# Attention with group norm on eight cores: the last score products over 65 rows, residuals and final tile rearranged

## The diff under test

From step 118 on, the second product of the scores runs over 65 rows in place of 48: the 17 rows more multiply zeros of `qk2` (set early by GpSimd; row 64 of the last half's tokens is zeroed by VectorE after the last row maxima). From step 116 on VectorE makes three of four residuals of p in place of one of two. The second half's last transposition (`last_turn(1)`) moves ahead of the first half's last shares. The last output tile is computed whole at the end in two banks, 256 tokens each, and added and stored in two parts. PROJ's three products with ones become one, whose three columns VectorE adds.

```diff
@@ -131,6 +131,8 @@

     def low_by_dve(g):

+        if g >= STEPS - FIRST + 2:
+            return g % 4 != 0
         return g % 2 == 1 and (g // 2 % 8 != KEYS_PAIR or g >= STEPS - HS)

     def lows_before(g):
@@ -188,6 +190,7 @@
         w_sum = sb("w_sum", [P, 3 + CT], F32)
         ones = sb("ones", [P, P], F32)
         w_exp = sb("w_exp", [P, 4], I32)
+        proj_sum = sb("proj_sum", [P, 1], F32)
         w_down = sb("w_down", [P, 4], F32)
         w_up = sb("w_up", [P, 4], F32)
         w_pair = sb("w_pair", [P, 1], F32)
@@ -250,6 +253,9 @@
         last_ps = [[score_ps[0], score_ps[1], o_ps[0][:]], [score_ps[2], score_ps[3], o_ps[1][:]]]

         LAST_SCORES = {(0, 0): STEPS - 4, (0, 1): STEPS - 4, (1, 0): STEPS - 2, (1, 1): STEPS - 2}
+
+
+        FINAL_PARTS, FINAL_BANKS = (slice(0, HALF // 2), slice(HALF // 2, HALF)), (last_ps[NH - 1][CT - 1], sm_ps[0][:])

         def aux_bank(n):
             kind, i = BANK_OF[n]
@@ -309,17 +315,18 @@
         on_ready = sem("on_ready")
         ohi_ready = sem("ohi_ready")
         olo_ready = sem("olo_ready")
+        zero_row_ready = sem("zero_row_ready")
         last_turned = sem("last_turned")
         ot_hi_ready = sem("ot_hi_ready")
         ot_lo_ready = sem("ot_lo_ready")
         last_full = sem("last_full")
         last_done = sem("last_done")

-        CONSTS = 4 + 1 + 2 * HEADS
+        CONSTS = 4 + 1 + 2 * HEADS + 1

         def rows_ready(u):

-            return 4 + 1 + 2 * (u + 1)
+            return 4 + 1 + 2 * (u + 1) + (u == HEADS - 1)

         def tokens(half):
             return slice(half * HALF, (half + 1) * HALF)
@@ -342,6 +349,11 @@

         def row_bank(n):
             return (o_ps[(n + 1) % 2][:] if row_with_values(n) else sm_ps[0][:])[0:QT, 0:P]
+
+        def whole_rows(g):
+
+
+            return g >= STEPS - FIRST + 4

         def v_heads(i):

@@ -402,10 +414,14 @@
             for n in range(rows_sent, HALVES):
                 row(n)
             for half in range(NH):
-                for t in range(CT):
+                for t in range(CT - (half == NH - 1)):
                     sp.wait_ge(last_done, CT * half + t + 1)
                     sp.dma_start(out[:, t, tokens(half)], x_res[:, t, tokens(half)]).then_inc(out_done, 16)
-            sp.wait_ge(out_done, 16 * NH * CT)
+            for part, c in enumerate(FINAL_PARTS):
+                tk = slice((NH - 1) * HALF + c.start, (NH - 1) * HALF + c.stop)
+                sp.wait_ge(last_done, NH * CT + part)
+                sp.dma_start(out[:, CT - 1, tk], x_res[:, CT - 1, tk]).then_inc(out_done, 16)
+            sp.wait_ge(out_done, 16 * (NH * CT - 1 + len(FINAL_PARTS)))


         @block.tensor
@@ -504,8 +520,7 @@
                                                       for w, h in ((wqkv_hi, h_hi), (wqkv_lo, h_hi), (wqkv_hi, h_lo))])
                 elif kind == "proj":
                     pe.wait_ge(wsum_done, PROJ + CT)
-                    for t in range(CT):
-                        mm = nc.tensor.matmul(bank[:, 0:1], ones[:], w_sum[:, PROJ + t:PROJ + t + 1], start=(t == 0), stop=(t == CT - 1))
+                    mm = nc.tensor.matmul(bank[:, 0:CT], ones[:], w_sum[:, PROJ:PROJ + CT], start=True, stop=True)
                 else:

                     t, src = i // 2, (o_hi, o_lo)[i % 2]
@@ -579,7 +594,10 @@

                 u, i = divmod(g, HS)
                 half, mt = divmod(i, NT)
-                nc.tensor.matmul(score_ps[g % SCORES], kx[u][0:D, mt * P:mt * P + P], qk2[u][0:D, tokens(half)], start=False, stop=True)\
+                if whole_rows(g):
+                    pe.wait_ge(zero_row_ready, 1)
+                rows = UP + 1 if whole_rows(g) else D
+                nc.tensor.matmul(score_ps[g % SCORES], kx[u][0:rows, mt * P:mt * P + P], qk2[u][0:rows, tokens(half)], start=False, stop=True)\
                     .then_inc(score_full, 1)

             def values(g):
@@ -608,6 +626,10 @@
                 n = HALVES - NH + half
                 if half == 0:
                     pe.wait_ge(sm_free, STEPS // 2)
+                else:
+
+                    pe.wait_ge(ot_hi_ready, half)
+                    pe.wait_ge(ot_lo_ready, half)
                 for part in (HI, LO):
                     pe.wait_ge((ohi_ready, olo_ready)[part], n + 1)
                     for q in range(QT):
@@ -630,16 +652,30 @@
                         nc.tensor.matmul(last_ps[half][t], w[:, k, o], ot[:, part, k, tokens(half)],
                                          start=(k == 0 and n == 0), stop=False, skip_group_check=True)

-            def last_shares(half):
-
-                for t in range(CT):
+            def last_shares(half, tiles):
+
+                for t in tiles:
                     o = slice(t * P, t * P + P)
                     for n, (w, part) in enumerate(PROJ_TERMS):
                         if t == 0 and n == 0:
+
                             pe.wait_ge(ot_hi_ready, half + 1)
                             pe.wait_ge(ot_lo_ready, half + 1)
                         mm = nc.tensor.matmul(last_ps[half][t], w[:, CT - 1, o], ot[:, part, CT - 1, tokens(half)],
                                               start=False, stop=(n == len(PROJ_TERMS) - 1), skip_group_check=True)
+                    mm.then_inc(last_full, 1)
+
+            def final_shares():
+
+                t = CT - 1
+                o = slice(t * P, t * P + P)
+                pe.wait_ge(o_free, HALVES)
+                for bank, c in zip(FINAL_BANKS, FINAL_PARTS):
+                    tk = slice((NH - 1) * HALF + c.start, (NH - 1) * HALF + c.stop)
+                    for k in range(CT):
+                        for n, (w, part) in enumerate(PROJ_TERMS):
+                            mm = nc.tensor.matmul(bank[:, c], w[:, k, o], ot[:, part, k, tk], start=(k == 0 and n == 0),
+                                                  stop=(k == CT - 1 and n == len(PROJ_TERMS) - 1), skip_group_check=True)
                     mm.then_inc(last_full, 1)

             pe.wait_ge(const_done, 4)
@@ -681,10 +717,10 @@
             last_turn(0)
             first_shares(1, 1)
             first_shares(0, CT - 1)
-            last_shares(0)
             last_turn(1)
-            first_shares(1, CT - 1)
-            last_shares(1)
+            last_shares(0, range(CT))
+            last_shares(1, range(CT - 1))
+            final_shares()


         @block.scalar
@@ -833,6 +869,7 @@
                 one = slice(i, i + 1)
                 if i == PROJ:
                     dve.wait_ge(aux_free, AUX_NUMBER["proj", 0] + 1)
+                    chain(nc.vector.tensor_scalar(w_exp[:, one], proj_sum[:].bitcast(I32), 1, 0x7F800000, ALU.logical_shift_right, ALU.bitwise_and))
                 else:
                     dve.wait_ge(dve_step, steps_done[0])
                 nc.vector.tensor_scalar(w_down[:, one].bitcast(I32), w_exp[:, one], -1.0, float((2 * F32_BIAS - HALF_BIAS + NORM_LOG2) << 23),
@@ -874,8 +911,7 @@
                     ins = nc.vector.tensor_tensor(v_heads(i)[:, :, 0:D], bank[:, 0:C // 2].rearrange("p (h d) -> p h d", d=D),
                                                   v_heads(i)[:, :, D:2 * D], ALU.subtract)
                 elif kind == "proj":
-                    ins = nc.vector.tensor_scalar(w_exp[:, PROJ:PROJ + 1], bank[:, 0:1].bitcast(I32), 1, 0x7F800000,
-                                                  ALU.logical_shift_right, ALU.bitwise_and)
+                    ins = nc.vector.tensor_reduce(proj_sum[:], bank[:, 0:CT], mybir.AxisListType.X, ALU.add)
                 else:
                     ins = nc.vector.tensor_copy(ot[:, i % 2, i // 2, :], bank.bitcast(F16))
                 ins.then_inc(aux_free, 1)
@@ -953,6 +989,13 @@
                 dve.wait_ge(last_full, CT * half + t + 1)
                 dve.wait_ge(res_ready, t + 1)
                 nc.vector.scalar_tensor_tensor(x_res[:, t, c], last_ps[half][t], out_scale[:, 0:1], x_res[:, t, c],
+                                               ALU.mult, ALU.add).then_inc(last_done, 1)
+
+            def final_sum(part, c):
+                half, t = NH - 1, CT - 1
+                tk = slice(half * HALF + c.start, half * HALF + c.stop)
+                dve.wait_ge(last_full, NH * CT + part)
+                nc.vector.scalar_tensor_tensor(x_res[:, t, tk], FINAL_BANKS[part][:, c], out_scale[:, 0:1], x_res[:, t, tk],
                                                ALU.mult, ALU.add).then_inc(last_done, 1)

             def score_factors(last_power):
@@ -1035,6 +1078,10 @@
                         half_maxima(s // NT)
                 if s % NT == 0 and 0 < s // NT - 1 < HALVES:
                     row_copy(s // NT - 1)
+                if s == STEPS:
+
+                    dve.wait_ge(sm_full, STEPS)
+                    nc.vector.memset(qk2[HEADS - 1][UP:UP + 1, tokens(NH - 1)], 0.0).then_inc(zero_row_ready, 1)
                 for f in (g - 2, g - 1):
                     if 0 <= f < STEPS and low_by_dve(f):
                         p_low(f)
```

(13 more changed lines are left out.)

## The program it belongs to

```python
x = x + attention(group_norm(x))   # x: (8, 384, 32, 32), so N = 1024 tokens of C = 384
def group_norm(v, G=32, eps=1e-05): ...        # mean and variance per group
def attention(x, w_qkv, w_proj, b_proj):       # 8 heads of 48
    tokens = x.reshape(B, C, N).transpose(0, 2, 1)
    q, k, v = split(tokens @ w_qkv.T)          # into heads
    attn = softmax(einsum('bhnd,bhmd->bhnm', q, k) * 48 ** -0.5)
    out = einsum('bhnm,bhmd->bhnd', attn, v).transpose(0, 2, 1, 3).reshape(B, N, C)
    return (out @ w_proj.T + b_proj).transpose(0, 2, 1).reshape(B, C, H, W)
```

## Where the time went without the edit

| what | before |
|---|---|
| measured time, median | 193.4 us |
| the profiled execution's own time | 192.89 us |
| span of the slowest core in it | 191.0 us |
| spans of the eight cores | 189.0 to 191.0 us |
| granted TensorE clock | 1.00 of full on the slowest core |
| TensorE busy | 173.7 us, 91% |
| VectorE busy | 149.7 us, 78% |
| ScalarE busy | 131.5 us, 69% |
| GpSimd busy | 130.5 us, 68% |

### Profiler output for the unedited kernel

One profiled execution on the slowest core, in us unless ns is written; L12 is line 12 of the kernel. 1 busy time (PEld: TensorE's weight loads), 2 busy tenths in 40 slices (PEclk: granted clock), 3 DMA queues, 4 the chain that ended last, 5 costly groups with the idle time before them and its releaser, 6 DMA issues. The chain is left out here.

```text
span 191.0 us, 4857 instructions; the slowest of 8 cores (189.0 to 191.0 us)
## 1 busy us (share of the span) xinstructions
PE 173.7 (91%) x1827; PEld 92.1 (48%) x1827; DVE 149.7 (78%) x350; ACT 131.5 (69%) x215; POOL 130.5 (68%) x139
## 2 busy tenths in 40 slices
PE   0049999999999999999999999999999999999992
PEld 0047442653564545454556554554554455545550
DVE  2469777868869687879787979899899998984354
ACT  2039576667877887877787887988999988762310
POOL 7000028997458666865788699899999999999100
PEclk9999999999999999999999999999999999999999
DMA  5993003534112020112010110200100000000025
GB/s 127 271 307 119 0 0 87 140 88 122 33 34 64 3 62 3 35 33 62 3 54 9 41 26 3 60 6 5 43 19 4 0 5 0 4 0 3 0 112 220
DMA packets 6655, 10.55 MB, mean 55 GB/s; under 512 B 1512, under 2 KB 2664, under 8 KB 6632
## 3 DMA queue, kind: packets, MB, share of 16 engines
q1 hardware_dynamic: 6632, 10.25, 18.8%
HBM read 3.93 MB, written 1.57 MB: 29 GB/s over the span
## 5 line engine op out<-in xcount | busy, mean ns | idle before, releaser
L1127 POOL TENSOR_TENSOR p_lo<-p_f 128x512 f16<-128x512 f32 x71 | 89.2, 1267 | 22.1 <-ACT p_f L738 21.6
L738 ACT ACTIVATE p_f<-score_ps 128x1024 f32<-128x1024 f32 x64 | 65.3, 1020 | 3.9 <-PE score_ps L582 3.9
L905 DVE CUSTOM_DVE_ANT_0 pair_max<-sm_ps,excess 128x512 bf16<-128x512 f32 x64 | 44.0, 688 | 9.4 <-ACT excess L761 8.6
L761 ACT ACTIVATE excess<-sm_ps 128x512 f32<-128x512 f32 x64 | 38.3, 598 | 17.5 <-PE sm_ps L542 15.5
L919 DVE TENSOR_TENSOR p_lo<-p_f 128x512 f16<-128x512 f32 x57 | 49.5, 869 | 1.0 <-ACT p_f L738 1.0
L600 PEld LDWEIGHTS o_ps<-v_sb,p_f 128*128 128x128 bf16 x512 | 37.3, 97 | 15.0 <-issue 10.0
L600 PE MATMUL o_ps<-v_sb,p_f 128*128 128x97 f16 x512 | 44.4, 205 | 0.0
L602 PE MATMUL o_ps<-v_sb,p_lo 128*128 128x49 f16 x512 | 42.6, 185 | 0.0
L582 PE MATMUL score_ps<-qk,kx 48*128 48x512 f16 x128 | 38.7, 381 | 0.0
L576 PE MATMUL score_ps<-qx,kx 112*128 112x512 f16 (+1 forms) x128 | 38.1, 379 | 0.0
L602 PEld LDWEIGHTS o_ps<-v_sb,p_lo 128*128 128x128 f16 x512 | 37.1, 96 | 0.8
(11 more groups left out here) (149 smaller groups left out, 276.8 us busy)
## 6 DMA issues: line engine op xcount, KB each, us to landing
p_f<-w_qkv_t SPq DMA_DIRECT2D x3, 576.0 KB, 9.8
x_res<-x SPq DMA_DIRECT2D x6, 256.0 KB, 5.5
out<-x_res SPq DMA_DIRECT2D x6, 256.0 KB, 2.1
qk<-qk SPq DMA_DIRECT2D x12, 96.0 KB, 2.3
qx<-qk SPq DMA_DIRECT2D x11, 96.0 KB, 2.3
kx<-qk SPq DMA_DIRECT2D x11, 96.0 KB, 2.3
wp_st<-w_proj_t SPq DMA_DIRECT2D x1, 576.0 KB, 11.3
qx<-qk SPq DMA_DIRECT2D x5, 64.0 KB, 2.0
```

Source lines behind the costliest of these rows:

```text
L738: nc.scalar.activation(p_f[:, r:r + 2, :].rearrange("p r n -> p (r n)"), score_all[:, b * HALF:(b + 2) * HALF], ACT.Exp, scale=SCALE)\
L761: nc.scalar.activation(excess[:, k % 2, :], sm_ps[0][:], ACT.Relu).then_inc(excess_ready, 1)
L905: nc.vector.tensor_tensor_reduce(pair_max[:, k % 2, :], sm_ps[1][:], excess[:, k % 2, :], 1.0, LEAST, ALU.add, ALU.max, max_row[:, n % 2, ...
L1127: nc.gpsimd.tensor_tensor(p_lo[:, r, :], p_f[:, r, :], p_hi[:, r, :], ALU.subtract).then_inc(plo_pool, 1)
```

## A guess before measuring

It took TensorE to set the pace in the late periods, with ScalarE waiting for the scores. Its terms, 1.0 (rows) + 0.5 (end) + 0.1 (PROJ) = 1.6 us less, went with a forecast of 191.6 us, range 190.4 to 193.1 us.

## Measured

Run time went down by 0.77%.

The changed kernel takes 191.39 us (median of 13 runs, lowest 190.51) against 193.4 us before (median of 13, lowest 192.11). The ratio is 0.9923, 95% interval 0.9896 to 0.995. On 192.7 us before this is 1.5 us less, between 1.0 and 2.0. In 6 of the 13 runs before and in 5 of the 13 after, some cores took some 17 us longer at a granted clock of 0.85; the medians count these runs, the ratios and the 192.7 us leave them out. Kernels are therefore compared by their ratios.

What follows compares the result with a forecast made beforehand.

Steps and rivals of the forecast that it cites:

- the main cause: Late second score products over 65 rows in place of 48: 0.2 us a period, five periods from step 118, 1.0 us.
- the smallest of its claims: Moving late residuals of p to VectorE adds no product; the backlog should be absorbed; no term in the sum.
- two small extras of a late period: On TensorE, 0.11 us on the second products and 0.10 us on the first value product; both go with 65 rows.
- VectorE's backlog: Three residuals in two periods, about 2.85 us, at 0.77 to 1.50 us each; absorbed, as value products come three periods behind.
- GpSimd's last chain: Division and residual of the last head but one end sooner, as they must if TensorE gets there 1 us earlier.
- The strongest way to the other side: VectorE takes 1.2 us or more a residual, TensorE waits for last value products; about 194.5 us; no chance of its own given.
- PROJ's sum in one product: PROJ's single product saves perhaps 0.2 us, part given back in one more small VectorE step; 0.1 us in the sum.
- The last tile in two parts: At the end, last addition from 0.74 to about 0.4 us and last store from 256 to 128 KB: together some 0.5 us.

## Afterwards

### Why the prediction was right, and where its terms were off

The forecast was 191.6 us, 1.6 us less than before by its sum, in a range of 190.4 to 193.1 us; measured were 191.39 us and 1.5 us (1.0 to 2.0) less by the ratio. (Its base is not said: 1.6 us off the median of 193.4 us gives 191.8, off 192.7 us it gives 191.1.) The sign, the size and the main cause held. Two terms of the sum were mis-sized in opposite ways and made up for each other, which is luck, and the smallest of its claims, that moving the residuals would cost or bring nothing, hid a condition.

**The main cause: second products over more than 64 rows.** The main cause of the gain is that the last ten second products of the scores run over 65 rows in place of 48, which takes 0.2 us off each of five late periods. The prediction took two small extras of a late period, 0.11 us on the pair of second products and 0.10 us on the first value product behind it, for the price of going from many rows to few and back, and expected 1.0 us from five periods without it. The late period fell from 1.62 to 1.42 us. With the second products over 48 rows again and all else changed, the period was 1.62 us, the stretches from the first score product to the first late transposition took 1.04 us more, and the kernel 192.39 us, a ratio to before of 0.9967 against 0.9923. With 64 rows the period was 1.62 us too, with the same two extras. So this is a step between 64 and 65 rows, paid at each crossing; 17 more rows of zeros cost nothing, since the products of 512 columns add 0.43 us a pair at 65 rows as at 112. At a crossing the load of the next stationary operand began 0.3 us after the start of the product ahead and not beside it, and the next product started 0.31 us after that start in place of 0.22. In the Trainium skill, "TensorEngine Tiling (Array Packing)", sections "Available Configurations" and "Key Properties", row tiling has tiles of 64 rows, and "Mode switching requires drain". The delayed loads fit that: about 0.1 us at each crossing of 64 rows, and none between 65, 112 and 128 rows. That these products run as 64-row tiles is not shown by any trace.

**The residuals of p.** The prediction said that VectorE's backlog would be absorbed. It was: in the changed kernel VectorE makes them at 1.09 us each on average, later 0.74, and no value product waits for one. It gave the move no term, and said that GpSimd's last chain (division and residual of the last head but one) would end sooner, "which it must" if TensorE came 1 us earlier. What it missed is GpSimd's pace. With the residuals divided one to one again, the stretch from the last first product of the scores to the first late transposition took 7.4 us on five of eight cores in place of 6.7, since a residual on GpSimd takes 1.48 us beside a busy VectorE, more than the new period of 1.42 us; on the other three it took 6.8 us, and there the last chain ended 0.12 us before TensorE needed it. So by the traces the 1.04 us of the rows are there in full only with the move; the timed ratio of that run, 0.993 against 0.9923, does not resolve it. The strongest way to the other side, VectorE at 1.2 us or more for each and TensorE waiting, did not come, though single residuals took up to 1.52 us.

**PROJ's sum in one product.** The prediction gave it 0.2 us, less a part for one more step on VectorE: 0.1 us. The stretch from it to the first score product shrank from 4.65 to 4.21 us, and it took 4.65 us with the three products put back. The step that was off is the size of this term, a guess and not read from its row: three products of one column took six loads and six matmuls on TensorE, 0.69 us up to the next product, and the one of three columns takes two of each, 0.25 us. The extra VectorE step of 0.15 us did not lengthen the stretch.

**The last tile in two parts.** The prediction gave 0.5 us, part for the addition (0.74 us to about 0.4), part for a store of half the size. The addition took 0.48 us, and VectorE ended 0.27 us sooner after the transposition. From there to the end it was 2.58 us before and 2.60 us after, so nothing was left of the smaller store. The step that failed is the second: it took the store by itself. The same change brought all stores closer together, and landing of the 256 KB stores went from 2.1 to 2.9 us; with the old order and a whole last tile it was 2.1 us again. With the three stores of the first half left out, the time from VectorE's end to the core's end was 2.14 us, 0.46 us less, and 128 KB landed 1.8 us after their issue where 256 KB took 2.1. So a store of half the size is worth some 0.3 us when fewer stores lie ahead of it, and in the changed kernel the stores ahead took that back. That it is their closeness, and not their number alone, is argued from the issue times. In the Trainium skill, "DMA: Bandwidth & Descriptors", section "Anatomy of one DMA", the fit for GpSimd-issued transfers is a fixed 2.0 us and bytes at 436 GB/s, by which half of 256 KB would save an estimated 0.3 us. These stores are issued by SyncE; the run with fewer stores agrees in this difference (2.1 against 1.8 us), and not in the whole, an estimated 2.3 us by the fit for 128 KB.

**The sum.** By the traces: 1.04 us (rows, with the residuals moved), 0.44 us (PROJ), 0.27 us (the last addition), 0 (the store), 1.7 us in all, inside the 1.0 to 2.0 us of the ratio. The timed runs bear out the first term alone, and that narrowly. For PROJ and the tail, putting the part back left the ratio no higher (0.9901 and 0.9897 in four and six runs, against 0.9923), within intervals of 0.7 to 0.8 us to either side, which swamp terms of this size; their share of the total rests on stretches of the trace, not on the timing. Since the tail put back also let the stores go farther apart, it stays open whether the last tile in two parts brings anything in the time.

### What to carry to other kernels

Look at what the first product adds after the number of rows changes: here products over 48 or 64 rows next to ones over 112 and 128 cost 0.1 us at each crossing, and zeros up to 65 rows took the crossing away for nothing. When the pace of the leading engine rises, divide again what follows it: a helper whose step took 1.48 us was fast enough for 1.62 us and not for 1.42. To size a small store at the end, count the stores ahead of it in the queue.

### What the runs showed of the hardware that was not expected

- The step between 64 and 65 rows is sharp: 1.62 us a period at 48 and at 64 rows, 1.42 us at 65.
- At such a step the load of the next stationary operand did not run beside the product ahead: it began 0.3 us after that product's start, where it begins within 0.01 us otherwise.
- A float32 product of one column cost as much as one of three columns: three of one column took 0.69 us up to the next product, one of three columns 0.25 us.
- With a store of 128 KB as the last of seven the core ended no sooner after VectorE's end (2.60 us) than with one of 256 KB as the last of six (2.58 us); with three stores fewer ahead it was 2.14 us.
- From group norm to PROJ's sum the cores of one execution differ by over 1 us (22.7 to 24.7 us before). Changes of half a per cent are better read from stretches behind it than from a few totals.
